# Layer 1 of a two-layer GATv2 kernel: all projections of a quad first, then the sums of its four units, and a new order on VectorE

**Profile.** The page is one execution under the profiler, slowest core; times in us unless marked ns, Lnnn a source line. Parts: engine busy times, 40 slices in busy tenths (PEclk is TensorE's granted clock), DMA queues, the critical chain, the costliest instruction groups (busy, mean ns, idle before and its releaser), DMA issues. The chain is left out here.

```text
span 3822.3 us, 89063 instructions
## 1 busy us (share of the span) xinstructions
PE 3142.0 (82%) x31400; PEld 1860.8 (49%) x31400; DVE 2678.9 (70%) x6673; ACT 1943.8 (51%) x5497; POOL 2523.2 (66%) x1949
## 2 busy tenths in 40 slices
PE   0369999999999999994629799797997978559886
PEld 0235555555555555553515455454554535347663
DVE  3538888888888888886745466464664647489972
ACT  3346566666565666651316455454554544158761
POOL 4578787777787688406378888888888870556620
PEclk9989999999999999996759899898998988579997
DMA  3323333333333333214222233232332322211210
GB/s 61 60 51 71 77 86 81 74 90 83 73 84 81 74 90 83 71 53 101 54 48 61 60 69 75 61 75 61 69 75 61 76 59 44 40 32 37 44 39 23
DMA packets 417512, 249.11 MB, mean 65 GB/s; under 512 B 258173, under 2 KB 380449, under 8 KB 416562
## 3 DMA queue, kind: packets, MB, share of 16 engines
q0 software_dynamic: 97392, 70.80, 11.0%
q10 hardware_dynamic: 237600, 89.88, 9.2%
q1 hardware_dynamic: 82086, 82.74, 8.6%
HBM read 135.21 MB, written 105.95 MB: 63 GB/s over the span
## 5 line engine op out<-in xcount | busy, mean ns | idle before, releaser
L1011 PE MATMUL L_e_ps_z<-L_e_xT,L_w_abs 128*128 128x500 f32 x2700 | 1384.8, 623 | 196.0 <-ACT L_e_rl L1127 195.5
L598 POOL DMA_INDIRECT L_e_tiles<-in_x_dram,src_tile x800 | 1126.3, 1408 | 335.0 <-issue 233.2
L598 POOL DMA_INDIRECT L_e_tiles<-x_d,src_tile x800 | 1014.6, 1268 | 250.2 <-issue 241.3
L1127 ACT ACTIVATE L_e_rl<-L_e_ps_z 128x500 f32<-128x500 f32 x1350 | 778.9, 586 | 575.6 <-PE L_e_ps_z L1011 574.5
L1319 DVE SCALAR_TENSOR_TENSOR L_e_acc<-L_e_acc,L_e_row,L_e_ps_v 128x130 f32<-128x130 f32 (+1 forms) x1440 | 450.4, 313 | 629.0 <-PE L_e_ps_v L1073 468.0
L1011 PEld LDWEIGHTS L_e_ps_z<-L_e_xT,L_w_abs 128*128 128x128 f32 x2700 | 445.5, 191 | 482.4 <-issue 372.1
L642 ACT ACTIVATE L_e_xs<-L_e_tiles 125x64 f32 x1800 | 308.8, 249 | 395.8 <-issue 270.1
L1073 PEld LDWEIGHTS L_e_ps_v<-L_e_xs,L_e_p 125*64 125x64 f32 x8400 | 318.1, 141 | 359.6 <-issue 174.9
L1073 PE MATMUL L_e_ps_v<-L_e_xs,L_e_p 125*64 125x65 f32 x8400 | 425.8, 235 | 21.4 <-DVE L_e_acc L1319 17.5
L1118 ACT ACTIVATE L_e_xT<-L_e_ps_x 128x500 f32<-128x500 f32 x450 | 264.8, 588 | 235.0 <-PE L_e_ps_x L998 234.8
L1230 DVE SCALAR_TENSOR_TENSOR L_e_f<-L_e_rl,L_sign,L_e_f 128x500 f32<-128x500 f32 x450 | 331.0, 735 | 8.2 <-ACT L_e_rl L1127 5.4
(11 more groups left out here) (323 smaller groups left out, 4220.2 us busy)
## 6 DMA issues: line engine op xcount, KB each, us to landing
L_v_d<-L_e_acc ACTq DMA_DIRECT2D x225, 260.0 KB
L_e_dlb<-dloc_d SPq DMA_DIRECT2D x90, 468.8 KB, 4.8
L_v_d<-L_e_acc ACTq DMA_DIRECT2D x225, 130.0 KB
L_e_tiles<-in_x_dram,src_tile POOLq DMA_INDIRECT x800
L_e_tiles<-x_d,src_tile POOLq DMA_INDIRECT x800
L_e_lim<-limits_d SPq DMA_DIRECT2D x180, 39.1 KB
L_max_d<-L_e_me SPq DMA_DIRECT2D x45, 78.1 KB
L_e_lim<-limits_d SPq DMA_DIRECT2D x180, 19.5 KB
```

The source lines that it names most:

```text
L598: pool.indirect_dma_start(lay.tiles[:, g % TR * D:(g % TR + 1) * D], None, lay.x_rows, bass.IndirectOffsetOnAxis(k.src_tile[:, g:g + 1], 0 ...
L1011: pe.matmul(ps_z[part % ZR][:, 0:QT], lay.w_abs[:, part * 128:(part + 1) * 128], xT[q][:], start=True, stop=True).then_inc(s["z_ready"], 1)
L1127: act.activation(rl[n % NE][:], ps_z[part % ZR][:, 0:QT], ACT.Relu, scale=1.0 - SLOPE).then_inc(s["relu_done"], 1)
```

**Starting point.**

| | before |
|---|---|
| median of 3 runs | 3816.99 us (3813.29 to 3821.18) |
| the profiled execution | 3824.06 us, span 3822.3 us |
| busy over the span | PE 82%, DVE 70%, ACT 51%, POOL 66% |
| 900 to 1200 us (layer 1's edges) | PE 299.41, DVE 266.10, ACT 181.39 of 300 us, granted clock 1.00 |
| projections (L1011), both layers | 1384.8 us busy |

**Task.**

```python
xl = (x @ Wl).reshape(N, heads, Dh)
xr = (x @ Wr).reshape(N, heads, Dh)
e = jax.nn.leaky_relu(xl[src] + xr[dst], NEG_SLOPE)
logits = jnp.einsum('ehd,hd->eh', e, att)
m = jax.ops.segment_max(logits, dst, num_segments=n_nodes)
a = jnp.exp(logits - m[dst])
denom = jax.ops.segment_sum(a, dst, num_segments=n_nodes)
alpha = a / denom[dst]
out = jax.ops.segment_sum(alpha[:, :, None] * xl[src], dst, num_segments=n_nodes)
...
x = _layernorm(x + gatv2_two_layers(x))
x = _layernorm(x + mlp(x + segment_sum(x[src], dst)))
```

**Modification.** In layer 1 (`lay.norm` is false there) TensorE no longer puts two units' sums before each half of the projections: it does the four projections one after the other and then the sums of all four units. VectorE takes the combinations one quad after the turn in place of two (`lag(c, q, 1)`), and within a quad it does the chain's links in pairs, a weighing or scan between them, and the three combinations after them. Layer 2's order on both engines stays as it was, and no operation is added or taken away.

```diff
@@ TensorE, body
+                    add = c.after(3) and bc.there()
                     for half in range(2):
-                        if c.after(3) and bc.there():
+                        if add and lay.norm:
                             sums(bc, bq, 2 * half)
                             sums(bc, bq, 2 * half + 1)
                         if (c.after(1) or q >= 1) and zc.there():
                             for part in range(C // 2 * half, C // 2 * (half + 1)):
                                 project(zc, zq, part)
+                    if add and not lay.norm:
+                        for n in range(Q):
+                            sums(bc, bq, n)
                     if q == NQ - 1 and c.back(-1).there():
                         blocks[:] = window_blocks(c.back(-1))
@@ VectorE, body
-                    cc, cq = lag(c, q, 2)
+                    cc, cq = lag(c, q, 1)
...
-                    mix = (c.after(1) or q >= 2) and cc.there()
+                    mix = (c.after(1) or q >= 1) and cc.there()
...
-                    for n in range(Q):
-                        if mix and 1 <= n < C and not lay.norm:
-                            combine(cc, cq, n)
-                        if add:
-                            run(bc, bq, n)
...
+                    if add:
+                        run(bc, bq, 0)
+                        run(bc, bq, 1)
+                    if q < 3 and has3:
+                        weigh(three, q + 1)
+                    if q == 3 and has1:
+                        forward(one)
+                    if q == 4 and has1:
+                        backward(one)
+                    if add:
+                        run(bc, bq, 2)
+                        run(bc, bq, 3)
+                    if q == 3 and has1:
+                        carry(one)
+                    if q == 4 and has1:
+                        maxima(one)
+                        less(one)
+                    if mix:
+                        for part in range(1, C):
+                            combine(cc, cq, part)
+                    if q == 0 and has2:
+                        lowering(two)
+                    if q == 1 and c.back(-1).there():
+                        spread_hot(c.back(-1))
+                    if q == 2 and has2:
+                        sum_hot(two)
+                        keep_scale(two)
+                    if q == 3 and has2:
+                        weigh(two, 0)
+                    if q == 4 and has1:
+                        stage_row(one)
```

More of the change, by code:

```diff
@@ new lines, in body @@
+                    if lay.norm:
+                        for n in range(Q):
+                            if add:
+                                run(bc, bq, n)
+                            if q == 0 and n == 1 and has3:
+                                weigh(three, 1)
+                            if q == 0 and n == 3 and has2:
+                                lowering(two)
+                            if q == 1 and n == 1 and has3:
+                                weigh(three, 2)
+                            if q == 1 and n == 3 and c.back(-1).there():
+                                spread_hot(c.back(-1))
+                            if q == 2 and n == 1 and has3:
+                                weigh(three, 3)
+                            if q == 2 and n == 3 and has2:
+                                sum_hot(two)
+                                keep_scale(two)
+                            if q == 3 and n == 0 and has1:
+                                forward(one)
+                            if q == 3 and n == 1 and has1:
+                                carry(one)
+                            if q == 3 and n == 3 and has2:
+                                weigh(two, 0)
+                            if q == 4 and n == 0 and has1:
+                                backward(one)
+                            if q == 4 and n == 1 and has1:
+                                maxima(one)
+                            if q == 4 and n == 2 and has1:
+                                less(one)
+                            if q == 4 and n == 3 and has1:
+                                stage_row(one)
+                        return
```

**Effect.** Change in run time: +1.4%.

The changed kernel takes 3869.66 us (3867.49 to 3874.97, 6 runs) beside 3818.04 us before (6 runs on the same chips). The ratio is 1.0138, with a 95% interval of 1.0125 to 1.0151: 51.6 us slower. The profiled executions have spans of 3865.6 and 3822.3 us.

A forecast was written before the change was run, and what follows sets the result against it. The prediction took TensorE, busy 299.41 of 300 us, to set the pace in layer 1's edge pass. Its terms sum to +1.0 us a chunk, +42 us over 42 chunks, 38 taken: 3855 us, range 3800 to 3895 us.

The forecast's parts named there:

- A common quad wins 0.16 us: Layer 1's common quad: four units' sums at about 1.15 us bring turn to logits to 5.57 us, 0.16 us less.
- The first quad loses about 1.1 us: Each chunk's first quad: ScalarE's reading of 20 row places delays first relu and third projection, about 1.1 us more.
- The last quad loses some 0.5 us: Each chunk's last quad: TensorE's reading of its 20 block places stands behind short sums, some 0.5 us more.
- VectorE gives back 0.2 us a chunk: VectorE in layer 1: dependent links and combinations become neighbours, latencies uncovered, lowering late; costs 0.2 us a chunk.
- The sum: Layer 1's edge pass: +1.0 us a chunk; 42 chunks with sums make +42 us, of which 38 are taken.

**Why the prediction was right, and where it missed.**

The prediction was 3855 us, slower, in a range of 3800 to 3895 us; measured were 3869.66 us, with 3818.04 us before. The main cause is that the new order on TensorE uncovers two readings of 20 places from memory into registers, once in a chunk each. TensorE's own reading, of where the next chunk's blocks lie, makes the last quad 1.39 us longer than its neighbour; with that reading alone moved between two projections the kernel took 3822.07 us, 47.6 us less. ScalarE's reading of row places makes the first relu of a chunk late, and with it the third projection; with it alone moved to the end of the chunk before the kernel took 3826.33 us, 43.3 us less.

- **A common quad wins 0.16 us.** The forecast took this from a quad without sums at the layer's start, 4.42 us to its logits, and an estimate of 1.15 us for four units' sums. It held, with a size of 0.22 us (6.29 us before, 6.07 us after): the sums take 1.08 us from their start to that of the logits, and 4.42 and 1.08 are the 5.50 us that were measured. The gain lies in the sums (1.08 us against twice 0.62 us) and behind the turn (0.65 us to the next step against 0.75 us), and none in the projections (3.77 us against twice 1.87 us). The Trainium skill, "TensorE: Matmul & The Clock Gate", section "Step-by-step: what each phase is for", says that weight loads may be pulled ahead of running matmuls while the matmuls stay in order. The trace agrees between projections, whose weights load while the one before runs; a load of another shape behind the projections, for sums or logits, starts only together with its own first matmul, the load path idle for 0.74 us. The change takes one such step out of a quad, but the third projection's weights now wait for a relu in its place (0.86 us idle), and the projections win nothing.
- **The first quad loses about 1.1 us.** The forecast had ScalarE's reading, covered by the second sums until now, delay the third projection. The mechanism held, and nearly the cost too: without the transposes of maxima, 0.53 us, the quad takes 7.04 us against 6.07 us of a common quad, 0.97 us more. Before, the reading was covered, as forecast: a usual first quad took 6.84 us, which is 6.31 us without the transposes against 6.30 us. After its own gain the loss is 0.73 us, where the forecast had 0.94 us.
- **The last quad loses some 0.5 us.** This is the term that was mis-sized, by most. The mechanism was right: the reading ran under long projections before (1.36 us, all of it covered) and stands behind short sums now. But it costs 1.39 us, nearly three times the forecast. It lasts 1.88 us in the changed kernel and begins only 0.42 us after the first of the sums, so 0.73 us of it are covered and the logits start 1.31 us after the sums end. The Trainium skill, in the section "Architectural detail: the array is 16× 32×32, not 1× 128×128" of the same page, gives TensorE a queue of 64 entries, as many as the 32 loads and 32 matmuls of four units' sums; whether that is what keeps the reading from starting earlier no run here shows.
- **VectorE gives back 0.2 us a chunk.** This step failed for the change as it was made. With TensorE's half alone, and VectorE's order as before, the kernel took 3879.80 us, 10 us more than with the full change; from 400 to 1500 us TensorE's waits in the changed kernel name VectorE nowhere. The limit was real but lay behind the other two: once both readings were out of the way the kernel stopped at 3819.55 us and not at the 3779 us that the two gains would add up to. VectorE was then busy for 279 of 300 us, and its lowering, last in its quad, held TensorE up by 1.17 us a chunk. With the lowering put ahead of the combinations 22.5 us came off, to 3797.04 us.
- **The sum.** +1.0 us a chunk was forecast, and a usual chunk takes 1.23 us more. That it came so near is luck in part, as the misses cancel: the last quad was taken 0.9 us too cheap, the first quad 0.15 us and VectorE 0.2 us too dear, and the gain of five quads 0.3 us too small. In 41 chunks 1.23 us make 50 us; the kernel before had lost 9 us in six irregular chunks, one of them waiting for gathered rows, which the slower kernel does not lose. The forecast left out both that and 5.9 us behind the last turn (one pair of sums stood there 2.42 us for a link). These make the 48 us of the profiled executions; some 4 us of the 51.6 between the medians I did not locate.

What stays open is what VectorE's room is worth to TensorE's new order. With both readings moved and VectorE's old order the kernel took 3817.03 us, VectorE at 266 of 300 us; but there the links come late, and ScalarE, whose store waits for them, gives its copies late. No order that both saves VectorE's time and gives the links early was run.

**What to carry to other kernels.**

Reading 20 places into registers took an engine's sequencer 1.25 to 1.9 us here. It counts as no busy time and shows only as idle time put down to "issue" ahead of the next instruction, and as a TENSOR_LOAD record if one asks for its line. Two long projections beside it covered it and short sums did not, so look for every such reading before an order is changed. A loss that comes once in a period of five is read by quads, not from an average: three quads won 0.22 us each while two lost 1.90 us together. Look at the single periods too: one quad of 12.68 us had raised a mean by 0.2 us. And gains of edits that each free the same pacing engine do not add when a second engine stands at 93%: ask at what time per period each engine would stop it.

**What the runs showed of the hardware.**

- 20 places read on TensorE behind 64 short instructions left it idle for 1.31 us; placed between the second and the third projection, the same reading began 0.07 us behind the quad's start and cost nothing that the quad's 6.08 us (6.07 in its neighbour) shows. The reading itself lasted 1.36 us in the kernel before and 1.88 us in the changed one.
- The same number read on ScalarE lasted 1.25 us in the changed kernel and left ScalarE idle for 0.84 us ahead of its row copies in each of 32 chunks.
- VectorE was busy for 31.1 us a chunk with the operations that took 29.5 us in the old order, with a combination about as long as before (738 and 732 ns): what changed is how soon the next one starts, 0.84 us after a combination when it needs its result, 0.65 us when it does not.
- Moving either of two readings was worth 43 to 48 us, and moving both 50 us.
